# Token-major sum of memories, local part and residual in the first attention of a two-layer block, zero matmuls ahead and new instruction orders

### What is the reference?

```python
def attn0(x):                                  # layer 0: 16 heads of 8, 4 memories
    sq, sk, v = elu(q) + 1, elu(k) + 1, x @ w_v.T
    out_m = einsum('bhsd,mhde->mbhse', sq, memories)
    rel   = einsum('bhsd,mhd->mbhs', sq, memory_norms)
    out_m = out_m / clip(rel, EPS)[..., None]
    weights = softmax(rel.mean(axis=-1), axis=0)
    mem_out = einsum('mbhse,mbh->bhse', out_m, weights)
    num = einsum('bhsd,bhsde->bhse', sq, cumsum(sk outer v))
    den = clip(einsum('bhsd,bhsd->bhs', sq, cumsum(sk)), EPS)
    g = sigmoid(gate)
    out = g * mem_out + (1 - g) * num / den
    return out @ w_o.T
x = layernorm(x + attn0(x))                    # the change is in this line
x = layernorm(x + experts0(x))                 # 8 experts, top 2, and 2 shared
x = layernorm(x + attn1(x))                    # causal softmax attention, 8 heads of 128
x = layernorm(x + experts1(x))                 # 32 experts, top 8, and 1 shared
```

### What was edited?

The residual (as a matmul with the identity), the four memory products and the local part are summed in one bank, tokens on the partitions; for that the product of memories and `wo0` is made once (`memories_out`, step M). The local part goes to `y_sb` and is multiplied by `wo0` alone; the additions on VectorE and the transposes of y fall away. The weights' columns `wcol` are made before the denominators. 20 zero matmuls and two steps of `fillers` replace 13. The first weights load on ScalarE's queue; the second half of x and everything behind it on SyncE's queue waits for the first half and the weights. In the host's preparation the memories are laid out transposed. All order strings are new (shown in part).

```diff
@@ -82,7 +82,7 @@
 KV_RING = 8
 E_ORDER = (0, 2, 4, 6, 1, 3, 5, 7)
 BATCH_E = 4
-WARM = 13
+WARM, FILLERS = 20, 60
 UNITS = L1_HEADS * SEQS
 HELD_P = 5
 
@@ -105,29 +105,29 @@
 
 
 SP_ORDER = (
-    "WWWWWWWWWWWWWWWSRRRRRRRRSRRRRRRRRWWWWWWWSRRRRRRRRRRRRRRRRSRRRRRRRRRRRRRRRRNN"
+    "WWWWWWWWWWWSWRRWRRRRRRWWSWRRRRRRRRWWWWWWSRRRRRRRRRRRRRRRRSRRRRRRRRRRRRRRRRNN"
 )
 PE_ORDER = (
-    "AAAAaaBBBABAAAaAxABAABbxBBBbxyxxBxxxbxxxxxyyyxyyxyyyyFyFFxFyFFyFFEEFFFEFyFFyFEFEFFEEyFFFEFFFFEFFFFEF"
...
+    "wwAAAAaBBAAaMaAABAxAABABxxxxbBxxxxBxxxbxByBBbxxFFFyFFFxFEEEFFFFEFFFFyEFFFFEEEFFFFEFFFFyFFEFFFFyyyyyy"
...
 )
 ACT_ORDER = (
-    "AAVgVAAAaBaCBBWaWaWWWWbWxWWWWbbWxxWyxFFxFFFyFyFFyFyFFFFFFFFFFFFFWFFCFWCFWFCFCCCCWFcFcCuWcucCcuucCucc"
...
+    "AAVgVAAABBBaaMCaaWWxWbWWWWWWxxFxFyFWxWFbbWFFFWFFFFFFFFFFFFyFyFyFWyFFWFFWFCFFCFWWCFCCCCFWcFcCucFcCuWu"
...
 )
 DVE_ORDER = (
-    "AAgAAAAqAmaABAAAaBABBmBmamamamaaaBmBmmBBBbaBxbxxbxbBxbxbBxbxbbyyyyxxyxFyFFFyFyFFFFFFFyFyFFyFFFFFFFFF"
...
+    "AAgAAAAqBmaAAAAAaBaBmmABamamBamaamBmmaBxxbBxxbxBxBBbBBbbxxbFbFFxFFbFFbFFFFFFFyFFFFFFFFFFFFyFFFFFFFyy"
...
 )
 POOL_ORDER = (
-    "WWBWBWBBBWBWWWBWWBAWWWBFFFFFFFFFFFFFFFFWCWFWFFWFCFCWFCCCCCCCCCCCCCFCWFFCFWFFWWFFFFFDFFFFFFFDFDDDDDDD"
...
+    "WBWBWBWWBWWABBBBWWWWWFFWFFFFFFFFFFFBFFFWWFWCFFFFWFWFWFCFCCCWFCCCCCCCCCCCCFWFCFFWFFDFFFFFFFFDFDDDDDFD"
...
 )
 
 
@@ -188,6 +188,7 @@
         wcol = sb("wcol", [DEN, SEQS])
+        mw_sb = sb("mw_sb", [P, MEMS, P])
@@ -377,15 +379,16 @@
                     yield
 
             sp.dma_start(resid[:, cols(0)], xT[:, cols(0)]).then_inc(x_loaded[0], 16)
-            sp.dma_start(wl0_raw[:], w_l0).then_inc(wl0_loaded, 16)
             sp.dma_start(early_sb[:], early).then_inc(early_loaded, 16)
             sp.dma_start(gate_row[:], gate.partition_broadcast(SEQS)).then_inc(gates_loaded, 16)
             sp.dma_start(gate_col[REL:DEN, :], gate.rearrange("(h a) -> h a", a=1)).then_inc(gates_loaded, 16)
+            sp.wait_ge(x_loaded[0], 16)
+            sp.wait_ge(wl0_loaded, 16)
+            sp.dma_start(resid[:, cols(1)], xT[:, cols(1)]).then_inc(x_loaded[1], 16)
             sp.dma_start(late_sb[:], late).then_inc(late_loaded, 16)
             sp.dma_start(bias0_sb[:], bias0.partition_broadcast(P)).then_inc(late_loaded, 16)
-            sp.dma_start(resid[:, cols(1)], xT[:, cols(1)]).then_inc(x_loaded[1], 16)
+            sp.dma_start(ffn_dn[0][:], w_dn0).then_inc(dn_loaded[0], 16)
             sp.dma_start(l1_sb[:], second).then_inc(l1_loaded, 16)
-            sp.dma_start(ffn_dn[0][:], w_dn0).then_inc(dn_loaded[0], 16)
             sp.dma_start(ffn_dn[1][:], w_dn1).then_inc(dn_loaded[1], 16)
             in_order(SP_ORDER, dict(S=store_weights(), R=rows(), W=weights(), N=results()))
             sp.wait_ge(stored, 16 * GROUPS)
@@ -394,7 +397,7 @@
         @block.tensor
         def _(pe):
             def norm_tokens(n, where):
-                pe.wait_ge(y_ready, n + 1)
+                pe.wait_ge(y_ready, n + 1 - GROUPS)
                 for t in range(TILES):
                     last = nc.tensor.transpose(where[:, t * P:(t + 1) * P], y_sb[:, t * P:(t + 1) * P], ident)
                 last.then_inc(tok_ready, 1)
@@ -463,6 +466,15 @@
                     last.then_inc(tok_cum, 1)
                     yield
 
+            def memories_out():
+
+                pe.wait_ge(late_loaded, 32)
+                for m in range(MEMS):
+                    last = nc.tensor.matmul(bank[6][:, m * P:(m + 1) * P], mem_sb[:, m, :], wo0, start=(m == 0),
+                                            stop=(m == MEMS - 1), skip_group_check=True)
+                last.then_inc(mw_psum, 1)
+                yield
+
             def a0_projections(g):
                 b0, b1, b2, b3 = A0_BANKS[g]
                 xh, xl = x_hi[:, cols(g)], x_lo[:, cols(g)]
@@ -473,6 +485,7 @@
                                      stop=True).then_inc(ready, 1)
                     yield
                 pe.wait_ge(wv_wide, 2)
+                pe.wait_ge(mw_ready, 1)
                 for e in range(L0_D):
                     if e == 1:
                         pe.wait_ge(sk_ready[g], 1)
@@ -492,13 +505,13 @@
                 nc.tensor.matmul(b3[0:SEQS, 0:REL], qsum, norms_sb, start=True, stop=True).then_inc(relsum_ready, 1)
                 yield
                 pe.wait_ge(sm_in, g + 1)
+                pe.wait_ge(sm_out, g + 1)
+                nc.tensor.transpose(b3[0:REL, 0:SEQS], wrow, ident[0:SEQS, 0:SEQS]).then_inc(wT_ready, 1)
+                yield
+                pe.wait_ge(wcol_ready, g + 1)
                 nc.tensor.matmul(b3[0:REL, :], norms_sb, sq[:, g, :], start=True, stop=True)
                 pe.wait_ge(qk_ready[g], 1)
                 nc.tensor.matmul(b3[REL:DEN, :], headsum, cumk, start=True, stop=True).then_inc(den_ready, 1)
-                yield
-                pe.wait_ge(den_copied, g + 1)
-                pe.wait_ge(sm_out, g + 1)
-                nc.tensor.transpose(b3[0:REL, 0:SEQS], wrow, ident[0:SEQS, 0:SEQS]).then_inc(wT_ready, 1)
                 yield
 
             def a0_heads(g):
@@ -521,23 +534,40 @@
                 pe.wait_ge(fac_lo_ready, g + 1)
                 if g:
                     pe.wait_ge(kv_ready, L0_D)
-                for m in range(MEMS + 1):
+
+                def spread_factor(m):
                     if m >= 2:
                         pe.wait_ge(qm_ready, MEMS * g + m - 1)
                     one_hot = spread[:, m * P:(m + 1) * P]
                     nc.tensor.matmul((b2, b3)[m % 2][:], one_hot, fac_hi, start=True, stop=False)
                     nc.tensor.matmul((b2, b3)[m % 2][:], one_hot, fac_lo, start=False, stop=True).then_inc(spread_ready, 1)
-                    yield
+
+                def by_tokens(lhs, rhs, first=False, last=False):
+
+                    for t in range(TILES):
+                        c = slice(t * P, (t + 1) * P)
+                        mm = nc.tensor.matmul(b0[:, c], lhs[:, c], rhs, start=first and t == 0, stop=last and t == TILES - 1,
+                                              skip_group_check=True)
+                    return mm
+
+                spread_factor(0)
+                yield
+                spread_factor(1)
+                yield
                 pe.wait_ge(qkv_ready[g], L0_D)
+                by_tokens(resid[:, cols(g)], ident, first=True)
+                yield
+                if g == 0:
+                    pe.wait_ge(mw_ready, 1)
                 for m in range(MEMS):
                     pe.wait_ge(qm_ready, MEMS * g + m + 1)
-                    nc.tensor.matmul(b0[:], mem_sb[:, m, :], qm[:, m, :], start=(m == 0), stop=(m == MEMS - 1))\
-                        .then_inc(mem_done, 1)
-                    yield
-                pe.wait_ge(o_ready, g + 1)
-                nc.tensor.matmul(b2[:], wo0, qm[:, 1, :], start=True, stop=True).then_inc(wo_ready, 1)
-                yield
-                norm_tokens(NORM_A0[g], b3)
+                    by_tokens(qm[:, m, :], mw_sb[:, m, :]).then_inc(mem_done, 1)
+                    yield
+                    if m + 2 <= MEMS:
+                        spread_factor(m + 2)
+                        yield
+                pe.wait_ge(local_ready, 2 * g + 2)
+                by_tokens(y_sb, wo0, last=True).then_inc(tok_ready, 1)
                 yield
                 norm_features(NORM_A0[g], b3)
                 yield
@@ -664,7 +694,7 @@
                     if t == 0 and i == 0:
                         pe.wait_ge(cwT_ready, 1)
                     if t == 0 and i:
-                        pe.wait_ge(y_ready, (NORM_F0, NORM_F1)[PHASES[i - 1][0]][PHASES[i - 1][1]] + 1)
+                        pe.wait_ge(y_ready, (NORM_F0, NORM_F1)[PHASES[i - 1][0]][PHASES[i - 1][1]] + 1 - GROUPS)
                     if t == 0:
                         pe.wait_ge(dn_loaded[PHASES[i][0]], 16)
                     if n == ALL_TILES - 1:
@@ -685,13 +715,18 @@
                 norm_tokens(NORM_F1[1], PROJ)
                 yield
 
+            def fillers():
+                for _ in range(FILLERS):
+                    nc.tensor.matmul(bank[7][:, 0:P], z_sb[:, 0, :], z_sb[:, 0, :], start=True, stop=True)
+                    yield
+
             pe.wait_ge(set_up, 1)
             for _ in range(WARM):
                 nc.tensor.matmul(bank[7][:, 0:P], z_sb[:, 0, :], z_sb[:, 0, :], start=True, stop=True)
             in_order(PE_ORDER, dict(
                 A=a0_first(), a=a0_factors(0), x=a0_heads(0), B=a0_projections(1), b=a0_factors(1), y=a0_heads(1),
                 C=a1_scores(0), c=a1_turns(0), u=a1_values(0), D=a1_scores(1), d=a1_turns(1), v=a1_values(1),
-                F=up(), E=down(), N=last_norms()))
+                F=up(), E=down(), N=last_norms(), w=fillers(), M=memories_out()))
 
 
         @block.scalar
@@ -766,6 +801,11 @@
                 nc.scalar.activation(eq, b1[:], ACT.Exp, bias=minus_one[:]).then_inc(eq_ready, 1)
                 yield
 
+            def memories_out():
```

(73 more changed lines are left out.)

### Where does the old version spend its time?

How to read it: one execution, slowest core, us unless ns; L and a number is a source line. 1 busy time by engine, 2 the same in 40 slices (tenths; PEclk the granted TensorE clock), 3 DMA queues, 4 the chain that set the end, 5 groups by cost and what they waited for, 6 DMA issues and landing times.

```text
span 351.5 us, 4738 instructions; the slowest of 8 cores (343.3 to 351.5 us)
## 1 busy us (share of the span) xinstructions
PE 326.0 (93%) x1390; PEld 229.2 (65%) x1390; DVE 237.8 (68%) x648; ACT 145.3 (41%) x349; POOL 166.5 (47%) x177
## 2 busy tenths in 40 slices
PE   6989769569999999999999999999999999999990
PEld 6637524146666756688888765668888876676650
DVE  1469998946888745867554668685756546798444
ACT  3420311261253322657776452254766644243210
POOL 0001696761136653549535773364645535039721
PEclk9569989856999999999999999999999999999997
DMA  7921123331421210212000000543100000036600
GB/s 155 365 81 33 30 60 91 101 93 31 132 109 69 84 61 30 62 30 60 3 0 2 31 17 7 176 156 106 44 0 3 1 2 0 0 114 201 204 0 30
DMA packets 13133, 24.36 MB, mean 69 GB/s; under 512 B 2020, under 2 KB 3428, under 8 KB 12852
## 3 DMA queue, kind: packets, MB, share of 16 engines
q1 hardware_dynamic: 13108, 24.07, 21.9%
HBM read 23.37 MB, written 0.69 MB: 68 GB/s over the span
## 4 chain that ended last, share of the span: by engine, by line
PE 78%; DVE 13%; issue 4%; DMA 2%; ACT 1%; DVEq 1%; POOL 0%; SPq 0%; ACTq 0%; POOLq 0%
PE bank L676 16%; PE bank L289 12%; PE bank L291 12%; PE bank L290 12%; PE bank L629 4%; PE bank L593 4%; PE bank L617 3%; PE bank L592 2%; PE bank L631 2%; DMA wl_raw<-in_w_l 2%; PE bank L534 1%; DVE scratch L1065 1%; DVE scratch L1139 1%; DVE scratch L1101 1%; PE bank L414 1%
## 5 line engine op out<-in xcount | busy, mean ns | idle before, releaser
L1328 POOL TENSOR_TENSOR hid<-hid,row_w 128x512 f32<-128x512 f32 x63 | 80.9, 1291 | 54.2 <-DVE hid L1253 53.9
L873 ACT ACTIVATE hid<-bank 128x512 f32<-128x512 f32 x74 | 44.3, 599 | 86.5 <-PE bank L291 82.5
L289 PE MATMUL bank<-x_hi,ffn_hi 128*128 128x512 f32 x148 | 78.5, 530 | 0.5 <-DVE hid L1255 0.3
L1247 DVE SCALAR_TENSOR_TENSOR hid<-hid,bank 128x512 f32<-128x512 f32 x74 | 50.6, 684 | 35.3 <-ACT hid L873 35.2
L676 PE MATMUL bank<-hid,ffn_dn 128*128 128x512 f32 x148 | 73.4, 594 | 0.0
L291 PE MATMUL bank<-x_hi,ffn_lo 128*128 128x512 f32 x148 | 58.3, 394 | 0.0
L290 PE MATMUL bank<-x_lo,ffn_hi 128*128 128x512 f32 x148 | 58.0, 392 | 0.0
L1335 POOL TENSOR_TENSOR ffn_lo<-raw,ffn_hi 128x512 fp32r<-128x512 f32 (+1 forms) x19 | 27.8, 1464 | 54.8 <-ACT ffn_hi L884 54.8
L1253 DVE TENSOR_TENSOR hid<-bank,hid 128x512 f32<-128x512 f32 x64 | 44.2, 690 | 11.4 <-PE bank L291 9.8
L1316 POOL TENSOR_TENSOR scratch<-scratch 128x128 f32<-128x128 f32 x64 | 30.9, 506 | 25.6 <-DVE scratch L1229 25.6
L289 PEld LDWEIGHTS bank<-x_hi,ffn_hi 128*128 128x128 f32 x148 | 27.9, 188 | 17.7 <-issue 8.8
(11 more groups left out here) (194 smaller groups left out, 542.0 us busy)
## 6 DMA issues: line engine op xcount, KB each, us to landing
row_w<-cw_dram SPq DMA_DIRECT2D x64, 128.0 KB, 3.0
raw<-in_w_ffn SPq DMA_DIRECT2D x18, 256.0 KB, 2.6
row_w<-cw_dram SPq DMA_DIRECT2D x16, 256.0 KB, 3.5
ffn_dn<-in_w_dn SPq DMA_DIRECT2D x1, 1280.0 KB, 10.5
raw<-in_w_l SPq DMA_DIRECT2D x3, 384.0 KB, 3.3
ffn_dn<-in_w_dn SPq DMA_DIRECT2D x1, 1088.0 KB, 12.9
late_sb<-in_late SPq DMA_DIRECT2D x1, 952.0 KB, 7.3
resid<-in_xT SPq DMA_DIRECT2D x2, 256.0 KB, 6.2
```

The lines of the kernel that those rows point to most:

```text
L289: nc.tensor.matmul(out_, w_hi, m_hi, start=start, stop=False)
L873: nc.scalar.activation(hid[:, n % HELD, :], f_bank(n, 0)[:], ACT.Tanh, scale=0.5).then_inc(th_ready, 1)
L1247: nc.vector.scalar_tensor_tensor(out=h, in0=h, scalar=1.0, in1=f_bank(n, 0)[:], op0=ALU.add, op1=ALU.mult).then_inc(s_ready, 1)
L1328: nc.gpsimd.tensor_tensor(h, h, row_w[:, row, :], ALU.mult).then_inc(w_ready, 1)
```

### How long did it take before?

| | us |
|---|---|
| median of 3 runs (lowest, highest) | 352.94 (352.66, 353.36) |
| the profiled execution's own time | 353.29 |
| its span on the slowest core (4) | 351.5 |
| spans of cores 0 to 3 | 345.3, 343.3, 349.1, 344.0 |
| spans of cores 4 to 7 | 351.5, 344.1, 345.3, 351.5 |
| mean granted clock of cores 0 to 3 | 0.965, 0.964, 0.950, 0.969 |
| mean granted clock of cores 4 to 7 | 0.946, 0.965, 0.964, 0.945 |

### What did the forecast say?

The prediction took the end as set by when TensorE's nearly unbroken stretch, from about 86 us, starts and the work then left. Head, sums and orders: 353 - 7 - 2 - 6 gives 338 us, range 332 to 346.

### Faster or slower?

New time over old: 0.9616, so faster.

| | before | after |
|---|---|---|
| median, us (lowest, highest that the ratio takes in) | 353.15 (352.66, 353.36) | 339.71 (338.76, 340.21) |
| ratio, 95% interval | | 0.9616 [0.9579, 0.9654] |
| profiled execution: own time; slowest span | 353.29; 351.5 | 339.85; 338.1 |
| spans of the eight cores | 343.3 to 351.5 | 335.1 to 338.1 |
| mean granted clock | 0.945 to 0.969 | 0.979 to 0.987 |

The kernel is 3.8% faster, and the cores now lie within 3 us of each other instead of 8.

What follows compares the result with a forecast made beforehand.

Steps and rivals of the forecast that it cites:

- The end is fixed by when TensorE's full stretch starts and how much is left: From about 86 us TensorE hardly stops; the end is set by that stretch's start and the TensorE work then left.
- The stretch starts some 15 us sooner and takes in 8 us of group 1's work: First expert tiles start while group 1's factors and heads are open; claimed 6 us net after stalls.
- The head is worth 7 us: Before 25 us: second load queue, held large loads and 22 zero matmuls bridge the weight wait on every core; 7 us.
- if all cores behave like core 1: Condition of the 7 us: all cores like core 1, clock 1.00 from 10 to 25 us, ending at 343.3 us.
- The sums are worth 2 us: From 25 us on, VectorE the limit: two additions per group taken off it, about 2.5 us, entered as 2.
- The orders are worth 6 us net: Tiles started during group 1's factors and heads fill TensorE's idle time and keep the clock up; 6 us after stalls.
- The other side named in the prediction: Longer zero matmuls, late held-back loads, lower head clock on every core and order stalls: about 356 us; slower given 0.04.

### Why was the prediction right in its total and wrong in its terms?

The change has three parts: the head (22 zero matmuls in place of 13, the first weights on a second queue, the large loads held back), the sums (memories, local part and residual summed by tokens, with the product of memories and `wo0` made once and each memory product close behind the spread of its factor), and the orders (all order strings, and the new sequence of the factor steps). The main cause of the measured gain, 353.15 to 339.71 us, is the joint effect of the new instruction orders and the token-major sums. With the new head in all of the following kernels, adding the sums alone to the old orders made the kernel 2.9 us slower (351.57 to 354.51 us). Adding the orders alone gained 3.6 us (to 348.00 us). Adding both gained 11.9 us (to 339.71 us). The largest part of what the orders do is that the expert tiles of group 0 start while group 1's factors and heads are still open: putting those steps ahead of the first tile again, with nothing else altered, cost 9.1 us (348.77 us). Every order as before cost 14.8 us; no run separates the other 5.7 us.

- **The end is fixed by when TensorE's full stretch starts and how much is left: right.** The distance from the first expert tile to the end was 266.2 to 266.5 us on the eight cores before, whatever happened in the head, and 273.7 to 276.4 us after.
- **The stretch starts some 15 us sooner and takes in 8 us of group 1's work: right.** On the same core, one that kept its clock in the head before, it was 14.8 us (76.85 to 62.09 us) and 8.1 us.
- **The head is worth 7 us: mis-sized.** The step that failed was "if all cores behave like core 1", the core that ended first before. With the zero matmuls and the new loads alone, all cores did keep the granted clock at 1.00 from 10 to 25 us, but the kernel took 351.57 us. The real matmuls started at 7.9 to 8.8 us on all cores, not at 6.36 us as on core 1; between 66 and 86 us, where no part of the head acts, the clock was 0.57 to 0.65, where core 1 had 0.75; and the load that was held back made ScalarE wait 1.0 to 4.2 us in the old order. Under the new orders and sums the head is worth 4.8 us: with the old head the kernel took 344.54 us. There the cores that kept the clock ended at 334.1 us and the slowest at 342.9 us; with the new head all end between 335.1 and 338.1 us. So the new head saves the slow cores and costs the quick ones a microsecond or more.
- **The sums are worth 2 us: mis-sized, in both directions.** The additions are short, 0.69 us each. But their price is not their length. In the new orders with the old sums the kernel took 348.00 us, 8.3 us more than with the new sums. VectorE stood idle in front of the two additions of group 0, for 1.02 us and 1.22 us on the one core that kept its clock there, and for 2.84 to 3.38 us and 1.22 us on the seven where TensorE ran its memory products at the lower clock. The core that kept it ended 6.1 us later than after the change: its first expert tile came 3.5 us later, and the distance from there to the end was 2.6 us longer. In the old orders taking the additions away gained nothing: the statistics of group 0 began at 65.3 to 69.6 us, where the head alone had 62.5 to 68.0 us. TensorE waited 0.8 to 2.9 us for the once-made product ahead of them, and 4.5 us for GpSimd behind them and ahead of the first tile; the rest is not explained.
- **The orders are worth 6 us net: too small, if it is read as their share.** From sums and head in the old orders to the whole change it was 14.8 us (354.51 to 339.71 us); with the old sums only 3.6 us. The terms were taken one by one from the trace and added. That they came within 2 us of the total is luck: the head was too large and what orders and sums do together too small. The parts are not additive, so no single number per part exists.
- **The other side named in the prediction** was that zero matmuls and held-back loads delay the work, every core has the lower clock in the head, and the order stalls. The delay occurred: the real matmuls start at 8.3 to 8.9 us after the change. The late load did too where the head stood in the old orders, as the wait of ScalarE. In the change itself the new order has the step that needs the load further back, and it does not show. The lower clock in the head came on no core.

VectorE takes its instructions in their order. On a core at the lower clock, with new orders and old sums, it idled 3.38 us before the addition at 50.00 us, and ran a product and a scan of group 1 only behind the second addition, at 52.51 us, though TensorE had finished at 48.24 us the projection that the product reads. The Trainium skill, on the page "TensorE: Matmul & The Clock Gate", section "Architectural detail: the array is 16× 32×32, not 1× 128×128", says that ScalarE and VectorE are strict first-in first-out. The trace agrees.

In the kernel before, the clock in the head went with the hole in front of the first real matmul. Cores 4, 7 and 2 idled 2.08, 2.21 and 1.45 us there, and then fell to the 1.2 GHz level (core 4 has 0.88 from 9 to 10 us and 0.50 from 10 to 11 us). Cores 0, 3, 1 and 5 idled 1.13, 0.81, 0.51 and 0.51 us and stayed at 2.4 GHz. With 22 zero matmuls in place of 13 and nothing else changed, all eight cores had 1.00 from 10 to 25 us. The Trainium skill, on the same page, section "What's actually happening", says that the clock is halved by default and released by activity. The trace agrees in direction, by that run.

The times before were 353.15, 353.92 and 353.42 us in the three comparisons from which these runs come, so differences under 1 us between them carry nothing. Of the differences above, those of 2.9, 5.7, 8.3, 9.1, 11.9 and 14.8 us have ratios whose intervals do not overlap. The 3.6 us and the 4.8 us have intervals that do overlap, though in both cases every execution that the ratio takes in lies on its own side.

Left open: how far better places for the old additions and products would narrow the 8.3 us, how much of it is the token-major form and how much that each memory product follows its factor at once, how much of the orders' gain is from the new sequence of the factor steps (neither was run apart), and which later shifts in the strings, in the second attention and the last layer, add to the sum.

### What carries over to other kernels?

Where each engine runs a fixed order, an instruction's price is its length plus what its wait keeps back, and the latter can be larger than the former: in front of two additions of 0.7 us each VectorE stood idle 2.2 us, and 4.6 us where TensorE had meanwhile lost its clock. Before such a wait is put down to the order, compare a core that kept the clock. So an algebraic change that takes links out of a chain should be timed only with an order made for it; here each alone gained 3.6 us or lost 2.9 us, and both gained 11.9 us. To size a reorder, find where the saturated stretch starts and the fixed distance from there to the end, and ask what work can move behind that start; and when loads are held back, look for the step in every engine's order that reads them.

### What did the runs show of the hardware?

- An idle time of TensorE of 1.45 us or more in front of the first real matmuls was followed by the lower level of the clock on every core where it occurred before the change, and 1.13 us or less on none. With the loads alone changed, two cores with 1.6 us and one with 3.4 us lost it, and one with 0.90 us did not. It is no full rule: with the old head under the new orders and sums two cores with 0.20 and 0.47 us had a clock of 0.77 from 10 to 25 us as well, the fall coming between 15 and 16 us behind a later wait of 1.21 and 2.20 us.
- Equal cores can part at the clock alone. With new orders and old sums two cores ran within 0.1 us of each other up to 40 us, both with an idle time of TensorE of 1.6 us before 38.9 us; then one fell to 0.50 and the other stayed at 1.00, and they ended at 345.7 and 342.3 us.
- The granted clock in the records is 1.00 from the start, yet the first zero matmuls do not run at full rate. TensorE's zero matmuls on core 7 after the change, in windows of 1 us (window, length, busy TensorE and weight loads, clock, DMA):

```profile
4.00:5.00 1.00, 1.00 (x6) 1.00 (x6) 1.00 0.51 137
5.00:6.00 1.00, 1.00 (x8) 1.00 (x7) 1.00 0.40 113
6.00:7.00 1.00, 1.00 (x12) 1.00 (x11) 1.00 1.10 301
```

Six starts in a microsecond become twelve between 5 and 7 us, with no change of the clock column. The rate reads like a first stretch at half speed that the column does not show; no run here tests that. The Trainium skill, on the page "TensorE: Matmul & The Clock Gate", section "Seeing it yourself", says that clock events in traces have been seen to be unreliable, and this fits it.
- Each core's weights are ready at its own time, 4.40 and 6.72 us for the same load on cores 7 and 3 after the change (the start of ScalarE's first instruction that reads them). A hole that shows on one core need not show on the next, and the slowest core decides.
